# Making the small matrix M for two batches at once in a LoRA feed-forward kernel

### Which function is being tuned?

```python
Bx    = einsum('bni,bri->bnr', x, B[ids]);  c = einsum('bnr,bor->bno', Bx, A[ids])
base  = einsum('bsi,oi->bso', c, W_org)
q     = einsum('bi,ki->bk', c.mean(axis=1), Wq)
coeff = softmax(einsum('bk,ek->be', q, lora_keys) / sqrt(128))
delta = einsum('be,bser,ero->bso', coeff, einsum('bsi,eir->bser', c, lora_down), lora_up)
y     = x + base + delta
```

### What does the change do?

Batches 0 and 1, 2 and 3, 4 and 5 form groups whose M is made in one round, batch by batch in rows 0 to 15 and 16 to 31 of each 32-row tile; 6 and 7 are groups of one. `pick_m` and `delta` then have 32 columns of weights, B x of the second batch of a pair is summed into rows 16 to 31 by a second sum matrix, and `updates` multiplies over all 32 rows (the other batch's rows of B x are zero). The two sum matrices are copied on the chip from 48 columns of `head`, where there were 128. B x has four buffers, M still two. The order of work on all engines is written out anew; the start of TensorE's and ScalarE's are below. GpSimd clears `wat`, which now lies in two of the buffers of B x.

```diff
+GROUPS = ((0, 1), (2, 3), (4, 5), (6,), (7,))
-    xr = sb("xr", [P, 2, S])
+    xr = sb("xr", [P, 4, S])
...
-    nc.tensor.matmul(bx_ps[:, :], sum_sb, xq[:, :], start=True, stop=True).then_inc(x_mm, 1)
+    nc.tensor.matmul(bx_ps[:, :], sum_sb[:, PART[b], :, :].rearrange("p n m -> p (n m)"), xq[:, :],
+                     start=True, stop=True).then_inc(x_mm, 1)
...
-def delta(b, k, first, end):
+def delta(g, k, first, end):
+    b, n = GROUPS[g][0], len(GROUPS[g])
     if k == 0:
-        pe.wait_ge(g_scaled_done, b * 2 + 2)
+        pe.wait_ge(g_scaled_done, (b + n) * 2)
     for j in range(OJ):
-        mm = nc.tensor.matmul(m_ps[TILE * j:TILE * j + R, :], g_scaled[:, k, :],
+        mm = nc.tensor.matmul(m_ps[TILE * j:TILE * j + n * R, :], g_scaled[:, k, 0:n * R],
                               up_sb[:, k, j * S:(j + 1) * S], start=first, stop=end)
...
+def m_of(g):
+    pick_m(g, True, False)
+    for k in range(KE):
+        delta(g, k, False, k == KE - 1)
...
     w_chunk(11)
-    pe.wait_ge(up_in, 16)
-    delta(0, 0, True, False)
     w_chunk(12)
-    delta(0, 1, False, False)
-    w_chunk(13)
-    delta(0, 2, False, False)
-    w_chunk(14)
-    delta(0, 3, False, False)
-    w_chunk(15)
-    bx(1, 0)
-    pick_m(0, False, True)
-    bx(1, 1)
-    for b in range(NB):
-        updates(b, 0)
...
+    bx(1, 0)
+    bx(1, 1)
+    w_chunk(13)
+    bx(1, 2)
+    bx(1, 3)
+    w_chunk(14)
+    add_quarters(1)
+    scores(1)
+    w_chunk(15)
+    pe.wait_ge(up_in, 16)
+    for k in range(KE):
+        delta(0, k, k == 0, False)
+    pick_m(0, False, True)
+    updates(0, 0)
+    updates(0, 1)
+    bx(2, 0)
+    bx(2, 1)
+    updates(0, 2)
+    bx(2, 2)
+    bx(2, 3)
+    updates(0, 3)
+    add_quarters(2)
+    updates(1, 0)
+    scores(2)
+    updates(1, 1)
+    updates(1, 2)
+    for q in range(XP):
+        bx(3, q)
+    updates(1, 3)
+    add_quarters(3)
+    scores(3)
+    m_of(1)
...
+    store(0, 0)
+    quarters(2)
+    x_rows(2)
+    store(0, 1)
+    exponentials(2)
+    store(1, 0)
+    quarters(3)
+    x_rows(3)
+    exponentials(3)
+    store(1, 1)
+    copy_m(1)
```

More of the change, by code:

```diff
@@ L12 @@
 TILE = 32
+GROUPS = ((0, 1), (2, 3), (4, 5), (6,), (7,))
+GROUP = {b: g for g, batches in enumerate(GROUPS) for b in batches}
+PART = {b: batches.index(b) for batches in GROUPS for b in batches}
 W_PARTS = ((0, 2), (2, 4), (4, 8), (8, 10), (10, 14), (14, 16))
@@ L31, in lora_ffn @@
     K = GW - ER
-    E = HW - AW - P - R - 1 - NB
+    E = HW - AW - (TILE + R) - R - 1 - NB
     LAST = NB - 1
@@ L63, in lora_ffn @@
         gt = sb("gt", [P, KE, NB * R])
-        wat = sb("wat", [P, NB, P])
+        wat = xr[:, 2:4, :].rearrange("p i s -> p (i s)").rearrange("p (b m) -> p b m", b=NB)
         pick = sb("pick", [P, NB, R])
[L66 to L70, removed]
+        g_scaled = sb("g_scaled", [P, KE, 2 * R])
+        CW = TILE + R
+        sum_in = head_sb[:, AW:AW + CW]
+        keys_sb = head_sb[:, AW + CW:AW + CW + E]
+        row_sb = head_sb[:, AW + CW + E:AW + CW + E + R]
+        adapter_sb = head_sb[:, AW + CW + E + R:AW + CW + E + R + 1]
+        sum_sb = sb("sum_sb", [P, 2, P // TILE, TILE])
         ids_i = head_sb[:, HW - NB:HW].bitcast(I32)
@@ L76, in lora_ffn @@
         sum_wide = sb("sum_wide", [P, P])
[L77 to L80, removed]
+        neg_max = sb("neg_max", [P, 2])
+        sexp = sb("sexp", [P, 2, E])
+        ssum = sb("ssum", [P, 2])
+        srec = sb("srec", [P, 2])
         b_all = xs[:, C * S:C * S + NA * C * R]
@@ L112, in lora_ffn @@
         ids_cast = sem("ids_cast")
+        sum_set = sem("sum_set")
         pick_set = sem("pick_set")
@@ L268, in add_quarters, with pick_m @@
                 pe.wait_ge(xq_done, b + 1)
-                nc.tensor.matmul(bx_ps[:, :], sum_sb, xq[:, :], start=True, stop=True).then_inc(x_mm, 1)
+                if b == 0:
+                    pe.wait_ge(sum_set, 2)
+                nc.tensor.matmul(bx_ps[:, :], sum_sb[:, PART[b], :, :].rearrange("p n m -> p (n m)"), xq[:, :],
+                                 start=True, stop=True).then_inc(x_mm, 1)
             def scores(b):
                 pe.wait_ge(wide_done, b + 1)
-                if b > 0:
-                    pe.wait_ge(m_copied, b)
-                nc.tensor.matmul(m_ps[:, 0:E], sum_wide[:, :], ka[:, b, :],
+                if GROUP[b] > 0 and PART[b] == 0:
+                    pe.wait_ge(m_copied, GROUP[b])
+                at = PART[b] * E
+                nc.tensor.matmul(m_ps[:, at:at + E], sum_wide[:, :], ka[:, b, :],
                                  start=True, stop=True).then_inc(scores_mm, 1)
-            def pick_m(b, first, end):
+            def pick_m(g, first, end):
+                b, n = GROUPS[g][0], len(GROUPS[g])
                 for j in range(OJ):
                     if first and j == 0:
-                        pe.wait_ge(exp_done, b + 1)
-                    if b == 0:
+                        pe.wait_ge(exp_done, b + n)
+                    if g == 0:
                         pe.wait_ge((p_act, p_dve)[j % 2], j // 2 + 1)
-                    mm = nc.tensor.matmul(m_ps[TILE * j:TILE * j + R, :], pick[:, b, :],
+                    mm = nc.tensor.matmul(m_ps[TILE * j:TILE * j + n * R, :],
+                                          pick[:, b:b + n, :].rearrange("p b r -> p (b r)"),
                                           p_sb[:, j * S:(j + 1) * S], start=first, stop=end)
@@ L296, in delta @@
                     mm.then_inc(m_mm, 1)
+            def m_of(g):
+                pick_m(g, True, False)
+                for k in range(KE):
+                    delta(g, k, False, k == KE - 1)
             def updates(b, i):
+                g = GROUP[b]
+                height = len(GROUPS[g]) * R
                 if i == 0:
-                    pe.wait_ge(m_copied, b + 1)
+                    pe.wait_ge(m_copied, g + 1)
                 for h in range(2):
@@ L305, in updates @@
                     for j in (2 * h, 2 * h + 1):
-                        rows = slice(TILE * j, TILE * j + R)
+                        rows = slice(TILE * j, TILE * j + height)
                         bank = n % PAIRS * 2 + j % 2
                         mm = nc.tensor.matmul(y_ps[:, bank * S:(bank + 1) * S],
-                                              m_sb[rows, b % 2, i * P:(i + 1) * P], xr[rows, b % 2, :],
+                                              m_sb[rows, g % 2, i * P:(i + 1) * P], xr[rows, b % 4, :],
                                               start=True, stop=True)
@@ L335, in _ @@
             w_chunk(11)
-            pe.wait_ge(up_in, 16)
-            delta(0, 0, True, False)
-            w_chunk(12)
-            delta(0, 1, False, False)
-            w_chunk(13)
-            delta(0, 2, False, False)
-            w_chunk(14)
-            delta(0, 3, False, False)
-            w_chunk(15)
-            bx(1, 0)
-            pick_m(0, False, True)
-            bx(1, 1)
-            for b in range(NB):
-                updates(b, 0)
[L351 to L378, removed]
@@ new lines, in _ @@
+            w_chunk(12)
+            bx(1, 0)
[7 more added lines that the diff above has]
+            w_chunk(15)
+            pe.wait_ge(up_in, 16)
+            for k in range(KE):
+                delta(0, k, k == 0, False)
+            pick_m(0, False, True)
+            updates(0, 0)
[3 more added lines that the diff above has]
+            updates(0, 2)
@@ new lines, in _ @@
+            bx(2, 2)
[12 more added lines that the diff above has]
+            m_of(1)
+            updates(2, 0)
+            updates(2, 1)
+            bx(4, 0)
+            bx(4, 1)
+            updates(2, 2)
+            updates(2, 3)
@@ new lines, in _ @@
+            bx(4, 2)
+            bx(4, 3)
+            updates(3, 0)
+            add_quarters(4)
+            scores(4)
+            updates(3, 1)
+            bx(5, 0)
+            bx(5, 1)
+            updates(3, 2)
+            updates(3, 3)
+            bx(5, 2)
+            bx(5, 3)
+            add_quarters(5)
+            scores(5)
+            m_of(2)
+            for i in range(XP):
+                updates(4, i)
+            bx(6, 0)
+            bx(6, 1)
+            updates(5, 0)
@@ new lines, in _ @@
+            updates(5, 1)
+            bx(6, 2)
+            bx(6, 3)
+            updates(5, 2)
+            add_quarters(6)
+            scores(6)
+            updates(5, 3)
+            m_of(3)
+            updates(6, 0)
+            bx(7, 0)
+            bx(7, 1)
+            updates(6, 1)
+            updates(6, 2)
+            updates(6, 3)
+            bx(7, 2)
+            bx(7, 3)
+            add_quarters(7)
+            scores(7)
+            m_of(4)
+            for i in range(XP):
+                updates(7, i)
@@ L383, in _ @@
                 ids[0:1, 0:NB], engines=[mybir.EngineType.Pool], min_val=0, max_val=NA - 1)
+            nc.gpsimd.memset(wat[:, :, :], 0.0).then_inc(wat_cleared, 1)
             pool.wait_ge(b_in, 16)
```

(114 more changed lines are left out.)

### Where does the old version spend its time?

One profiled execution on the slowest core, in us unless ns is written; L12 is line 12 of the kernel. 1 busy time (PEld: TensorE's weight loads), 2 busy tenths in 40 slices (PEclk: granted clock), 3 DMA queues, 4 the chain that ended last, 5 costly groups with the idle time before them and its releaser, 6 DMA issues.

```text
span 227.6 us, 2477 instructions
## 1 busy us (share of the span) xinstructions
PE 206.2 (91%) x1088; PEld 74.1 (33%) x1088; DVE 85.0 (37%) x106; ACT 24.7 (11%) x62; POOL 3.0 (1%) x12
## 2 busy tenths in 40 slices
PE   7499999999999999999999999999799998987800
PEld 3155556443434333323232232322222312222200
DVE  2000010000000100148579484894942866554910
ACT  2000020000011000213120121202201300111000
POOL 0000040000000000000000000000000000000000
PEclk9889999999999999999999999999859999799555
DMA  6999999999999999999999999999999999999995
GB/s 221 433 428 441 409 475 420 420 418 464 409 449 400 441 446 403 443 443 441 415 412 420 432 435 428 423 432 429 432 432 419 438 429 429 449 420 449 412 426 245
DMA packets 5626, 95.65 MB, mean 420 GB/s; under 512 B 624, under 2 KB 624, under 8 KB 624
## 3 DMA queue, kind: packets, MB, share of 16 engines
q1 hardware_dynamic: 3456, 60.82, 62.8%
q10 hardware_dynamic: 2160, 34.69, 35.8%
HBM read 61.95 MB, written 33.55 MB: 420 GB/s over the span
## 4 chain that ended last, share of the span: by engine, by line
PE 63%; DMA 21%; DVE 11%; ACT 1%; issue 0%
PE y_ps L223 25%; DVE xs L478 10%; PE bx_ps L262 9%; DMA out_y<-xs 9%; DMA xs<-in_x 8%; PE m_ps L293 8%; PE y_ps L308 8%; PE y_ps L215 7%; DMA head_sb<-in_head 4%; PE m_ps L284 2%; PE y_ps L216 2%; PE bx_ps L269 1%; PE y_ps L244 1%; ACT m_sb L423 1%; DVE g_scaled L468 0%; PE y_ps L235 0%
## 5 line engine op out<-in xcount | busy, mean ns | idle before, releaser
L478 DVE TENSOR_TENSOR xs<-y_ps,xs 128x1024 f32<-128x1024 f32 x64 | 75.1, 1219 | 39.6 <-PE y_ps L308 39.4
L223 PE MATMUL y_ps<-xs,head_sb 128*128 128x512 f32 x128 | 57.5, 598 | 0.0
L308 PE MATMUL y_ps<-xr,m_sb 16*128 16x512 f32 x256 | 46.0, 680 | 2.4 <-ACT m_sb L423 1.4
L262 PE MATMUL bx_ps<-xs,b_sb 128*32 128x512 f32 x256 | 34.1, 635 | 1.6 <-DMA xs<-in_x 1.6
L223 PEld LDWEIGHTS y_ps<-xs,head_sb 128*128 128x128 f32 x128 | 23.5, 190 | 30.9 <-issue 30.9
L293 PE MATMUL m_ps<-up_sb,g_scaled 128*16 128x512 f32 x256 | 30.0, 602 | 0.2 <-DVE g_scaled L468 0.2
L308 PEld LDWEIGHTS y_ps<-xr,m_sb 16*128 16x128 f32 x256 | 14.6, 192 | 28.7 <-DVE xs L478 14.3
L215 PE MATMUL y_ps<-xs,head_sb 128*128 128x512 f32 x32 | 18.0, 647 | 2.9 <-DMA head_sb<-in_head 2.9
L458 DVE TENSOR_REDUCE neg_max<-m_ps 128x1 f32<-128x8 f32 x8 | 1.3, 159 | 40.5 <-PE m_ps L275 40.5
L262 PEld LDWEIGHTS bx_ps<-xs,b_sb 128*32 128x32 f32 x256 | 6.9, 113 | 24.5 <-issue 24.5
L293 PEld LDWEIGHTS m_ps<-up_sb,g_scaled 128*16 128x16 f32 x256 | 7.1, 99 | 22.2 <-issue 21.1
(11 more groups left out here) (34 smaller groups left out, 41.6 us busy)
## 6 DMA issues: line engine op xcount, KB each, us to landing
out_y<-xs ACTq DMA_DIRECT2D x12, 2048.0 KB, 20.1
xs<-in_x SPq DMA_DIRECT2D x4, 4096.0 KB, 24.9
xs<-in_x SPq DMA_DIRECT2D x8, 2048.0 KB, 18.6
xs<-in_w_main SPq DMA_DIRECT2D x4, 2048.0 KB, 26.2
xs<-in_w_main SPq DMA_DIRECT2D x2, 4096.0 KB, 19.9
out_y<-xs ACTq DMA_DIRECT2D x2, 4096.0 KB, 18.8
xs<-in_w_gq SPq DMA_DIRECT2D x4, 1280.0 KB, 12.5
up_sb<-in_up SPq DMA_DIRECT2D x1, 4096.0 KB, 29.8
```

Of the source, the lines that this page charges most:

```text
L223: mm = nc.tensor.matmul(y_ps[:, j * S:(j + 1) * S], a_sb[:, n, :], w_ring[:, at, j * S:(j + 1) * S], start=(n == 0), stop=(n == C - 1))
L262: mm = nc.tensor.matmul(bx_ps[at:at + TILE, :], b_sb[:, b, c * R:c * R + TILE], chunks(b, c), start=(c < 4), stop=(c >= C - 4))
L308: mm = nc.tensor.matmul(y_ps[:, bank * S:(bank + 1) * S], m_sb[rows, b % 2, i * P:(i + 1) * P], xr[rows, b % 2, :], start=True, stop=True)
L478: nc.vector.tensor_tensor(at, y_ps[:, pair:pair + 2 * S], at, ALU.add).then_inc(y_added, 1)
```

### How long did it take before?

| what | before |
|---|---|
| time, median of 3 (lowest to highest) | 229.3 us (229.3 to 229.44) |
| profiled execution: its time; span in the profile | 229.4 us; 227.6 us |
| busy: TensorE, VectorE, ScalarE | 206.2, 85.0, 24.7 us |
| moved: bytes, mean rate | 95.65 MB, 420 GB/s |
| issue of the loads of x: batch 1; half of 4; batch 2; batch 3 | 52.7; 70.2; 87.3; about 96.5 us |
| first store of y issued | 105.7 us |
| last VectorE sum ends | 216.9 us |

### What did the forecast say?

The prediction took the DMA engines to bound the kernel. It added 5.4 us for batch 2's late load to 229.3 and took off 0.1 for less head traffic: 234.6 us, 8 times in 10 between 231.3 and 237.8.

### Did it help?

The kernel now needs 4.9% more time.

| what | before | changed |
|---|---|---|
| time, median of 6 (lowest to highest) | 229.34 us (229.3 to 229.44) | 243.24 us (239.73 to 246.36) |
| ratio, with its 95% interval | 1 | 1.0494 (1.0454 to 1.0535): 240.7 us |
| profiled execution: its time; span | 229.4; 227.6 us | 246.4; 244.6 us |
| TensorE busy | 206.2 us | 207.0 us |
| load of batch 2 issued; first store issued | 87.3; 105.7 us | 99.1; 120.1 us |

TensorE's busy time did not fall, though picks and deltas did, by the pages from 39.3 to 26.2 us: the updates rose from 46.0 to 54.3 us.

The account below looks back on a forecast made before the run.

Parts of the forecast that it names:

- 13.2 us less work for TensorE: Three rounds of M taken off TensorE, 0.98 us of picks and 3.43 us of deltas each; shortens no transfer.
- TensorE stands still 8.6 us: At the start, ahead of W chunk 13: TensorE waits from about 81.7 until x of batch 1 lands at 90.3.
- issues the load of batch 2 at some 98.5 us: At the start: issue moves from 87.3 behind the wait, two slow quarters and chunk 13; landing near 110.2, 5.4 us late.
- the estimate of up to 2.4: Start-up of batch 2's load on empty queues: up to 2.4 us, from 0.21 unused of the last 11.6 us.
- stores and loads keep a backlog across the pairs' longer gaps: After batch 2's late landing: queues stay supplied, so the 5.4 us delay stays to the end.
- TensorE ahead at the end fills the idle share there: Last stretch: idle DMA share shrinks with TensorE ahead, at best 2.4 us, so 227 us; faster 0.07.
- the way to the other side: Strongest case for not slower: almost no hole at the stop, less idle at the end; faster 0.07, same 0.04.
- the sign: Whole kernel: slower, given a chance of 0.89.
- the first hole: At the start: nothing queued from 95.2 until batch 2's load is issued at some 98.5 us.

### Why was the prediction wrong?

The main cause of the slowdown is the order at the start. With two quarters of batch 1's down product put ahead of W chunk 13, TensorE waits for x of batch 1, chunk 13 ends late, and the load of batch 2, which needs that chunk's place, goes out at 99.1 us where it went at 87.3. That alone, done to the kernel before without any pairs, made 238.5 us of 229.3: 9.1 us, beside the changed kernel's 11.3. Taken back in the changed kernel (236.9 us) it saved 3.8 us, and 7.2 us once the end was mended too.

Point by point:

- *The DMA queues bound the kernel, so 13.2 us less work for TensorE buy nothing.* This held. Picks and deltas took 13.1 us less, and from 140 to 200 us the queues ran at 430 GB/s before and after. With the order at both ends mended and only batches 2 to 5 in pairs, two rounds of M fewer, the kernel took 230.3 us, 1.006 times before (1.0021 to 1.0099).
- *TensorE stands still 8.6 us, runs slowly, and issues the load of batch 2 at some 98.5 us; it lands at 110.2 us.* This held: a wait of 8.4 us, the issue at 99.1 us, the landing at 111.2 us, 6.4 us late where 5.4 was forecast. The hole in the traffic cost 5.6 to 6.8 us, by 430 GB/s, in the three traces with this start. The prediction's words put all of batch 1's down product ahead of chunk 13; the diff puts two quarters there and two behind it, and the sum counts two. The start on empty queues cost 2.5 us, near the estimate of up to 2.4, but that is luck: the estimate was the idle share of the last 11.6 us, where no load starts.
- *After that stores and loads keep a backlog across the pairs' longer gaps, so the delay stays to the end as it is.* This is the step that failed, in two places.
  - Behind the hole the queues were not full again. The stores came later still: the first at 120.1 us, before the change at 105.7. Loads of later batches wait for stores to land, so from 110 to 140 us the queues carried 346 to 393 GB/s and lost another 3.7 us (traced in the changed kernel with only batch 7's scores made earlier, which took 240.1 us). The prediction took the delay of one load for the delay of all. Chunk 13 ended 11.8 us late; half of batch 4, still queued, hid a part of that from the traffic only until the stores were due. In the traces with the first store at 105.7 to 108.9 us this stretch lost 0.2 to 0.6 us, in those with it at 111.7 to 120.1 us 2.8 to 4.0; no run moves the stores alone, so that they are the reason is read from the traces. The first pair adds to it, as its M waits for both batches: with the start and the end mended, taking it apart, in the order of the kernel before, gave back 2.7 us (1.0177 to 1.006), and the first store went out at 106.4 us and not at 111.7.
  - At the end the new order puts the second half of batch 7's down product, and so its scores and M, behind all updates of batch 6 (before, that half stood ahead of the last quarter of them), and the store of batch 6 waits, as before, behind batch 7's exponentials. With the start mended alone the queues fell to 66 GB/s from 205 to 210 us and the kernel took 236.9 us; with the scores of batch 7 made between batch 6's updates as well, 233.6 us: 3.5 us. With the start as changed the same mend gave 1.0489, beside 1.0494 and, measured again, 1.0598 without it: 0.1 to 2.5 us. How much of the 11.3 us lies at the end stays open.
- *TensorE ahead at the end fills the idle share there*, the way to the other side, did not come: in the kernel with the start mended 11.5 us passed between VectorE's last sum of batch 6 and its first of batch 7, where the kernel before has 6.3, and the queues ran nearly empty in them.

So the sign and the first hole were right and the sum was 6 us short, because it ended with the hole and put what follows at nothing.

### What carries over to other kernels?

Where the DMA queues bound a kernel, look at an instruction's place in an in-order engine for what it holds back: here a product whose input landed late stood ahead of the one that frees a buffer, and that place alone cost 9.1 us. A late load can cost more than its hole when stores free the places of later loads (here 9.1 us for a hole of 5.7); follow the delay to the first store and compare it with what is queued until then. Work done for two batches at once puts the first output off until both inputs are there. In this kernel that cost 2.7 us at the start, and the two pairs in the middle at most 1% together.

### What did the runs show of the hardware?

After the wait of 8.4 us, TensorE's granted clock was 0.50 (1.2 of 2.4 GHz) as it went on at 90.7 us, and 1.00 again by 98 us: two quarters took 3.64 us and not 1.85, chunk 13 took 4.80 and not 3.63, 3.0 us in all.
```profile
92.00:94.00 2.00, 2.00 (x12) 0.23 (x4) 0.00 (x0) 0.00 (x0) 0.00 (x0) 0.50 0.43 180
94.00:96.00 2.00, 2.00 (x6) 0.84 (x3) 0.00 (x0) 0.00 (x0) 0.00 (x0) 0.50 0.04 16
...
98.00:100.00 2.00, 2.00 (x15) 0.55 (x17) 0.00 (x0) 0.00 (x0) 0.00 (x0) 1.00 0.00 0
```

In the changed kernel a 4 MB load issued on empty queues took 12.1 us to land; in the kernel before, the same load landed 9.6 us behind the one ahead of it. The empty start thus costs 2.5 us.

Stores alone moved 426 GB/s at a share of 0.999 from 116 to 119 us where the second was issued (111.8 us) well before the first had landed, and 328 GB/s at 0.77 in the same 3 us where the second was issued only at 117.76, as the first ran out. The loss is at that change: in the middle of its transfer, from 114 to 117 us, the single store filled 0.973 of the engines and moved 415 GB/s. The Trainium skill, "DMA: Bandwidth & Descriptors", section "Issuing engines are not separate DMA queues", says that transfers started by the scalar and the sync engine run on the same 16 DMA engines and interleave; the trace agrees, as the two queues of the kernel before share 64.6% and 34.9% between 110 and 130 us, a sum of 99.5%.
